# Attention and expert layers on one core: second sequence's projection interleaved with the first maxima, v projected behind q and k, the maxima split in one go

## What was changed

The first sequence's four chunks are projected for q and k alone, then its v. The second sequence's four chunks are projected in pieces between the pairs of the first 44 maxima. In this stretch the score banks are fixed (3 to 6), the projection has banks 0 to 2. The second sequence's products with sine of the one half and cosine of the other go to GpSimd, fed by a ScalarE copy that adds the bias. v is copied by ScalarE without its bias, which is added to the normed outputs instead. The `largest` operations follow each other behind the last maximum of a half, and the "M" event comes one step later.

```diff
-    S_LEAD, M_LAG, PV_LAG = 12, 4, 2
+    S_LEAD, M_LAG, PV_LAG = 12, 5, 2
...
-    def opening():
-        for n in range(0, PER_HALF + S_LEAD, 2):
-            one, two = maxima(n), maxima(n + 1)
-            yield from (one[0], two[0], one[1], two[1])
-            yield from one[2:] + two[2:]
+    N_FRONT = PER_HALF + S_LEAD
+    def front_events():
+        units = iter(range(0, N_FRONT, 2))
+        def two():
+            n = next(units)
+            one, two = maxima(n), maxima(n + 1)
+            return [one[0], two[0], one[1], two[1]] + one[2:] + two[2:]
+        for c in range(NCB, NC):
+            for o in range(2):
+                yield ("A", c, o)
+                yield from two()
+                yield ("B", c, o)
+                yield from two()
+                yield ("V", c, o)
+                if o == 0 or c % 2:
+                    yield from two()
...
     def bank_of(event):
+        if event[0] == "M" and event[1] == 0:
+            return 7
+        if event[0] == "S" and event[1] < N_FRONT:
+            return 3 + 2 * (event[1] % 2) + event[2]
         return BANKS[turns[event] % 7]
...
 SyncE
+            for c in range(NCB, NC):
+                written(c, 0)
+                written(c, 1)
+                if c == NC - 1:
+                    max_rows_out(0)
...
 GpSimd
+            def rotated(c, o):
...
+                if c >= NCB:
+                    pool.wait_ge(s_bev, 2 * (c - NCB) + o + 1)
+                    nc.gpsimd.tensor_tensor(turned[:, o, 1], rot[:, o, 1], cos_sb[:, 1, cols], ALU.mult)
+                    nc.gpsimd.tensor_tensor(turned[:, o, 2], rot[:, o, 1], cos_sb[:, 0, cols], ALU.mult)
+                nc.gpsimd.tensor_tensor(rot[:, o, 0], turned[:, o, 0], turned[:, o, 1], ALU.subtract)
+                nc.gpsimd.tensor_tensor(rot[:, o, 1], turned[:, o, 2], turned[:, o, 3], ALU.add)
+            def low(c, o): ...   # rot less its high part, into stage
             for c in range(NC):
+                rotated(c, 0)
+                if c > NCB:
+                    low(c - 1, 1)
+                rotated(c, 1)
+                if c >= NCB:
+                    low(c, 0)
+            low(NC - 1, 1)
...
 TensorE
+            for event in front_events():
+                if event[0] == "S":
+                    max_scores(event)
+                elif event[0] == "M":
+                    max_rows(event)
+                elif event[0] == "V":
+                    ...                       # two v tiles into bank 2
+                else:
+                    ...                       # A: first halves, bank 0; B: second halves, bank 1
+                    project(c, o, kind == "B", banks[kind == "B"])
...
 ScalarE
+            for event in front_events():
+                if event[0] == "B":
+                    nc.scalar.activation(rot[:, o, 1], banks[1], ACT.Identity, bias=...)
+                    ...                       # high parts
+                elif event[0] == "V":
+                    for u in (2 * o, 2 * o + 1):
+                        put_values(c, u, banks[2][:, u % 2 * D:(u % 2 + 1) * D])
...
 VectorE
+            for event in front_events():
+                if event[0] == "A":
+                    rotate(c, o, banks[0:2], [four[0], four[3]])
+                elif event[0] == "S" and event[2] == 1:
+                    largest_of(event)
...
-                    if pending:
-                        largest(*pending.pop(0))
-                    if n % PER_HALF == PER_HALF - 1:
-                        pending = [(half, k) for k in range(3)]
-                elif event[0] == "M":
-                    while pending:
-                        largest(*pending.pop(0))
+                if n % PER_HALF == PER_HALF - 1:
+                    largest(half)             # reduce, copy, subtract, one behind the other
...
+                nc.vector.tensor_scalar(piece_at(k), piece_at(k), bv_sb[:, 1:2], None, ALU.add)
```

More of the change, by code:

```diff
@@ L98, in program @@
     stage_at = kq_at + 4 * 2 * S
[L99 to L101 removed]
+    stage = nc.alloc_sbuf_tensor_at("stage", [P, 2, 2, 2, QC], f32r, offset=stage_at)
+    front = arena[:, 2 * 2 * S:]
+    xt_sb = carve(front, NCB, DC, QC)
     wqk_sb = carve(front, DC, 4, P)
     wv_sb = carve(front, DC, D)
[L104 to L105 removed]
+    assert at[0] <= 4 * 4 * QC
     v_flat = v_all[:, :, :, :, :].rearrange("p g t h c -> p (g t h c)")
@@ L229, in maxima @@
         return out
-    def opening():
-        for n in range(0, PER_HALF + S_LEAD, 2):
-            one, two = maxima(n), maxima(n + 1)
-            yield from (one[0], two[0], one[1], two[1])
-            yield from one[2:] + two[2:]
+    N_FRONT = PER_HALF + S_LEAD
[3 more added lines that the diff above has]
+            n = next(units)
+            one, two = maxima(n), maxima(n + 1)
+            return [one[0], two[0], one[1], two[1]] + one[2:] + two[2:]
[8 more added lines that the diff above has]
+                    yield from two()
+        assert next(units, None) is None
     def of_step(g):
-        first, second = [maxima(PER_HALF + S_LEAD + 2 * g + k) for k in range(2)]
+        first, second = [maxima(N_FRONT + 2 * g + k) for k in range(2)]
         cut = [[x for x in m if x[0] == "S"] for m in (first, second)]
@@ L288, in s_place, with pair_rows @@
         return half, i // 4, i // 2 % 2, 1 - i % 2
+    def pair_rows(p, o, h, r):
+        b, hp = divmod(p, PPB)
+        row, hl = HD * (HPP * hp + h), ((0, 1, 0), (0, 0, 1))[o][r]
+        at_row = RW * h + HD * r
+        return kq[at_row:at_row + HD, p % 2, o, :].bitcast(f32), qkd[o, hl, row:row + HD, S * b:S * (b + 1)]
     def piece_half(k):
@@ L311, in _ @@
             sp.dma_start(bqk_sb[:, :], b_qk).then_inc(s_const, 16)
[L312 to L317, removed]
+            load_table(0)
@@ L318, in _ @@
+            for c in range(1, NCB):
+                load_x(c)
+                load_table(c)
+            sp.dma_start(wv_sb, w_v).then_inc(s_wv, 16)
+            sp.dma_start(bv_sb[:, :], b_v).then_inc(s_bvl, 16)
             sp.dma_start(bo_sb[:, :], b_o).then_inc(s_bol, 16)
             def written(c, o):
-                sp.wait_ge(s_lok if o else s_loq, c + 1)
+                sp.wait_ge(s_lo[o], c + 1)
                 for hl in range(2):
                     sp.dma_start(qkd[o, hl, :, c * QC:(c + 1) * QC].rearrange("(p a) t -> p a t", a=2),
-                                 stage[:, c % 2, o, hl].bitcast(f32)).then_inc(s_out2[c % 2], 16)
+                                 stage[:, o, hl].bitcast(f32)).then_inc(s_out2[o], 16)
@@ L327, in load_pair @@
             def load_pair(p):
[L329 to L336, removed]
@@ L338, in _, with max_rows_out @@
-            for c in range(NC):
+                for o, h, r in ((o, h, r) for o in range(2) for h in range(HPP) for r in range(3)):
+                    dst, src = pair_rows(p, o, h, r)
+                    sp.dma_start(dst, src).then_inc(s_kq[p % 2], 16)
+            def max_rows_out(half):
+                p, qh = divmod(half, 2)
+                sp.wait_ge(s_aread, a_turn["M", half] + 1)
+                sp.dma_start(md[half % 2], mrow[:, half % 2].bitcast(f32)).then_inc(s_md, 16)
+                sp.wait_ge(s_md, 16 * (half + 1))
+                for h in range(HPP):
+                    sp.dma_start(kq[RW * h + ROWS:RW * h + ROWS + 2, p % 2, 0, QH * qh:QH * (qh + 1)].bitcast(f32),
+                                 md[half % 2, 16 * h:16 * (h + 1)].rearrange("(l t) j -> l (t j)", l=2)).then_inc(s_m, 16)
@@ L339, in _ @@
+            for c in range(NCB):
                 written(c, 0)
                 written(c, 1)
[L341 to L349, removed]
@@ L350, in _ @@
-            for i in range(2):
-                sp.wait_ge(s_out2[i], 16 * 4 * (NC // 2))
+            for c in range(NCB, NCB + 2):
+                sp.wait_ge(s_pvv, 4 * (c - NCB + 1))
+                load_x(c)
+            for o in range(2):
+                sp.wait_ge(s_out2[o], 32 * NCB)
+            sp.wait_ge(s_kones, 2)
+            for h, r in ((h, r) for h in range(HPP) for r in range(3)):
+                dst, src = pair_rows(0, 0, h, r)
+                sp.dma_start(dst, src).then_inc(s_kq[0], 16)
@@ L353, in place @@
+            for c in range(NCB + 2, NC):
+                sp.wait_ge(s_pvv, 4 * (c - NCB + 1))
+                load_x(c)
+            for c in range(NCB, NC):
[3 more added lines that the diff above has]
+                    max_rows_out(0)
+            for o in range(2):
+                sp.wait_ge(s_out2[o], 32 * NC)
             def place(half):
@@ L537, in _ @@
-            for i in range(2):
-                pool.wait_ge(s_out2[i], 16 * 4 * (NC // 2))
+            nc.gpsimd.memset(v_all[:, :, :, :, HD:VW], 1.0).then_inc(s_ones, 1)
+            def rotated(c, o):
+                pool.wait_ge(s_mul, 2 * c + o + 1)
+                if c:
+                    pool.wait_ge(s_hi, 2 * (c - 1) + o + 1)
+                    pool.wait_ge(s_lo[o], c)
+                if c >= NCB:
```

(184 more changed lines are left out.)

101 lines of the change are left out of this document (34 added, 67 removed).

## The computation

```python
x = L0_attn_x                                   # [2, 2048, 256] float32
q, k, v = (heads(x @ w.T + b) for w, b in ...)  # 16 heads of 16
q = q * cos + rotate_half(q) * sin
k = k * cos + rotate_half(k) * sin
attn = softmax(q @ k.T / sqrt(16), axis=-1)
x = layernorm(x + (attn @ v) @ wo.T + bo)
gate = softmax of the 3 largest of x @ Wg       # 12 experts
y = sum over the 3 experts of gate * (gelu(x @ Wup + bup) @ Wdown + bdown)
out = layernorm(x + y)
```

## Baseline

| what | value |
|---|---|
| median of 3 runs | 2673.73 us (2659.04 to 2700.14) |
| the profiled execution's own time | 2626.97 us |
| its span | 2625.2 us |
| TensorE busy | 2361.5 us, 90% of the span |
| VectorE busy | 2135.2 us, 81% |
| ScalarE busy | 1763.1 us, 67% |
| GpSimd busy | 401.8 us, 15% |
| mean granted TensorE clock | 0.879 |

### Profiler output for the unedited kernel

One profiled execution on the slowest core, in us unless ns is written; L12 is line 12 of the kernel. 1 busy time (PEld: TensorE's weight loads), 2 busy tenths in 40 slices (PEclk: granted clock), 3 DMA queues, 4 the chain that ended last, 5 costly groups with the idle time before them and its releaser, 6 DMA issues.

```text
span 2625.2 us, 52071 instructions
## 1 busy us (share of the span) xinstructions
PE 2361.5 (90%) x18912; PEld 1370.8 (52%) x18912; DVE 2135.2 (81%) x3347; ACT 1763.1 (67%) x3383; POOL 401.8 (15%) x292
## 2 busy tenths in 40 slices
PE   7789999989999899999889999772799999999993
PEld 4433333323333333333323333362699999999993
DVE  4598978978789879898789995365688888888885
ACT  1128867857678668787658887521678787878781
POOL 4510000000000000000030000067122222322222
PEclk9859978978799879898779998865799999999996
DMA  5520210111122024022022010035455455546335
GB/s 197 180 41 6 34 29 18 22 30 22 18 30 34 6 30 98 6 34 30 6 30 34 14 26 6 13 131 171 134 160 133 117 131 160 136 116 161 78 57 142
DMA packets 111086, 185.14 MB, mean 71 GB/s; under 512 B 24144, under 2 KB 83792, under 8 KB 101712
## 3 DMA queue, kind: packets, MB, share of 16 engines
q1 hardware_dynamic: 89040, 154.26, 23.3%
q0 software_dynamic: 21888, 28.72, 5.9%
HBM read 191.85 MB, written 58.17 MB: 95 GB/s over the span
## 4 chain that ended last, share of the span: by engine, by line
PE 57%; DVE 31%; POOL 5%; issue 3%; ACT 2%; DMA 1%; SPq 0%; POOLq 0%; DVEq 0%; ACTq 0%
DVE mpart L981 22%; PE ring L672 15%; PE pv_bank L688 13%; PE ring L788 13%; PE ring L769 7%; PE pv_bank L769 7%; POOL slots L576 3%; DVE mpart L984 2%; DVE mpart L985 2%; DVE den L969 2%; PE ring L754 1%; DVE products L930 1%; ACT part L825 1%; ACT probs L844 1%; POOL rotated L532 1%
## 5 line engine op out<-in xcount | busy, mean ns | idle before, releaser
L844 ACT ACTIVATE probs<-ring 128x512 f32<-128x512 f32 x2048 | 1112.1, 595 | 339.7 <-PE ring L672 229.2
L981 DVE TENSOR_REDUCE mpart<-ring 128x2 f32<-128x1024 f32 x877 | 1069.1, 1223 | 165.4 <-PE ring L650 162.6
L672 PE MATMUL ring<-kq 50*128 50x512 f32 x2048 | 820.9, 483 | 27.4 <-DVE mpart L981 24.8
L650 PE MATMUL ring<-kq 48*128 48x512 f32 x2048 | 829.2, 496 | 14.6 <-DVE products L930 7.4
L688 PE MATMUL pv_bank<-probs,v_all 128*32 128x256 f32 x8192 | 723.8, 429 | 5.7 <-ACT part L825 5.7
L672 PEld LDWEIGHTS ring<-kq 50*128 50x128 f32 x2048 | 332.8, 203 | 514.0 <-DVE mpart L981 272.4
L788 PE MATMUL ring<-x_r,w_r 128*128 128x256 f32 x2880 | 403.0, 287 | 5.9 <-DVE w_r L1130 4.4
L688 PEld LDWEIGHTS pv_bank<-probs,v_all 128*32 128x32 f32 x8192 | 168.5, 112 | 413.6 <-issue 255.8
L788 PEld LDWEIGHTS ring<-x_r,w_r 128*128 128x128 f32 x2880 | 370.3, 194 | 6.5 <-issue 4.6
L650 PEld LDWEIGHTS ring<-kq 48*128 48x128 f32 x2048 | 336.9, 208 | 38.3 <-DVE mpart L981 26.1
L892 ACT ACTIVATE arena<-ring,bup_sb 128x256 f32<-128x256 f32 x480 | 244.8, 510 | 132.5 <-PE ring L788 130.3
(11 more groups left out here) (133 smaller groups left out, 1517.2 us busy)
## 6 DMA issues: line engine op xcount, KB each, us to landing
v_all<-w_exp SPq DMA_DIRECT2D x120, 1024.0 KB
kq<-turned SPq DMA_DIRECT2D x192, 128.0 KB, 5.9
turned<-stage SPq DMA_DIRECT2D x32, 512.0 KB, 3.9
arena<-slots SPq DMA_DIRECT2D x60, 264.0 KB, 3.2
bdn_sb<-b_exp SPq DMA_DIRECT2D x60, 128.0 KB, 2.1
arena<-x_t SPq DMA_DIRECT2D x8, 512.0 KB, 5.2
attn<-part SPq DMA_DIRECT2D x128, 32.0 KB, 2.3
den<-part SPq DMA_DIRECT2D x128, 32.0 KB, 2.3
```

The lines of the kernel that those rows point to most:

```text
L650: last = nc.tensor.matmul(dst, kq[rows, p % 2, 0, q_at:q_at + P], kq[rows, p % 2, 1, k_at:k_at + QC], start=True, stop=True)
L672: nc.tensor.matmul(dst, kq[rows, p % 2, 1, kt * P:(kt + 1) * P], kq[rows, p % 2, 0, q_at:q_at + QC], start=True, stop=True).then_inc(s_afu ...
L844: nc.scalar.activation(probs[:, g % 4, i, :], bank, ACT.Exp, scale=float(1.0 / np.sqrt(HD))).then_inc(s_aread, 1)
L981: nc.vector.tensor_reduce(two, ring[:, low:high + 1, :], X, ALU.max).then_inc(s_wread, 1)
```

## On the chip

New time over old: 0.9467, so faster.

| what | before | after |
|---|---|---|
| median of 10 runs | 2662.7 us (2636.59 to 2700.14) | 2516.41 us (2499.94 to 2531.35) |
| ratio | | 0.9467, 95% interval 0.9418 to 0.9517 |
| profiled execution: time, span | 2626.97, 2625.2 us | 2523.59, 2521.8 us |
| mean granted TensorE clock | 0.879 | 0.913 |
| first matmul of the maxima starts | 126.1 us | 72.7 us |

What follows compares the result with a forecast made beforehand. VectorE's work, nearly matched by GpSimd's, was to bound the new front, and TensorE's waits for VectorE's split were to go in attention: 28 + 35 - 3 = 60 us, from 2674 to 2614 us, 8 chances in 10 for 2572 to 2656.

Steps and rivals of the forecast that it cites:

- the two places: The front before attention, 28 us to be gained, and the maxima's hand-over in each half of attention, 35 us.
- a busier TensorE may be granted less clock, so I keep 35 us.: Attention: of 51 us of removed waits only 35 us counted, for less granted clock and a nearly full VectorE.
- The hand-over: Each half of attention: TensorE's 1.64 us wait for VectorE's last split goes in 31 later halves, 51 us, 35 kept.
- VectorE's three dependent operations: Attention: the split in one go makes VectorE pay a little for three operations in a row; no separate size.
- The front: Before attention: one sequence projected first, maxima start earlier, steps start near 154 us instead of 182, 28 us gained.
- The dense stretch: Front: maxima interleaved with the second sequence's projection, from about 64 us to near 142 us.
- the hole behind it: Front, after the maxima: last tensor passes GpSimd and is written before the maxima's rows go out, 12 us more.
- 64, 66 and 10 us: Front: start of the maxima, VectorE's work on 44 maxima and 16 products, and its waits at pair boundaries.
- The end: Behind attention: the bias added to the normed outputs costs about 3 us.
- The slower side: Front at half clock: TensorE bounds the interleaved stretch, about 122 us, steps near 197 us, 2690 us; slower: 0.03.

## Looking back

### Why the prediction was wrong

The direction and the two places were right; the time was not. Forecast were 60 us less, 2614 us, at least 2572 us; measured were 146 us less, 2516.4 us.

**The main cause of the outcome** is a wait of TensorE of about 1.5 us (mean 1.58 us), once in each half of attention, for the split of the maxima on VectorE. Behind it the granted clock fell to 1.2 GHz in 14 of 31 cases and stayed there for 205 us in all, at 0.43 us lost for each; at six of the others it was at half already. With the turning of the maxima one step later and nothing else changed, the kernel took 2509.3 us, ratio 0.950; the whole change took 2516.4 us, ratio 0.947.

**The step that failed: "a busier TensorE may be granted less clock, so I keep 35 us."** The hand-over was rightly found to be the larger part, and its wait rightly read as 1.6 us, 51 us in 31 halves (49.1 us were there in the profile, and 41 us of them went). 16 us of that were then taken off for the clock and for VectorE's three dependent operations. VectorE's part was real, 0.25 us a half or 8 us in all: with the turning one step later a half at full clock took 40.5 us with the split in one go and 40.25 us without. The clock went the other way: standing still cost clock, and steadier work kept it. Attention's clock rose from 0.88 to 0.92, its half-clock time fell from 368 to 219 us, and attention became 90.2 us shorter instead of 35. Halves that differed only in their time at half clock lost 0.43 us for each us of it, so 149 us less are 64 us. The halves at full clock went from 41.4 to 40.5 us, which is 27 us in 31; that is the wait by itself, less VectorE's part. The kernel before with the wait merely filled by useless matmuls came to 2563.6 us (ratio 0.971, interval 0.955 to 0.987), its attention 73.7 us shorter, although its halves at full clock were 0.3 us longer. That shows the clock's share by itself. The trace of the kernel before already held the sign: 14 of the 20 falls of its clock in attention stood 1.2 to 1.9 us behind such a wait.

The page "TensorE: Matmul & The Clock Gate" of the Trainium skill, section "Part 1: The HAM clock gate", calls the low clock the default and says that "activity releases the throttle". By that rule the removal of a wait would help the clock and not cost it, and the trace agrees: in the changed kernel, with its waits at the turning under 0.4 us, no fall stood behind one.

**The front: 28 us forecast, 15.5 us found.** The dense stretch was forecast as about 78 us and took 76 us (74 to 150 us), and the hole behind it was forecast as 12 us and took 11 us. Two terms were mis-sized. The maxima started at 73 us, not 64: the rows of q and k needed 17 us to come back from device memory, beside four loads of 512 KB. And the first step before stood at 176.4 us, not 182; a row that begins at 180 us cannot show it. The forecast's own terms for the maxima's end, 64, 66 and 10 us, add up to 140 us and not to its 142. In the times the front is hard to find: the change without its hand-over in attention gave 0.989, with an interval of 0.973 to 1.005.

**The end: 3 us forecast, 2.3 us found** between the last multiplication with v and the last store.

**The slower side**, an interleaved stretch bound by TensorE at half clock, did not come: it ran at 0.92 and 0.93 in the stretches from 75 and 125 us.

**The rest between 103 and 146 us.** The profiled pair differs by 103 us, the medians by 146 us. Runs of the kernel before spread with their clock: 2700.76 us at 0.849 and 2620.77 us at 0.881 on one chip. The profiled one, at 0.879 and 2626.97 us, was among those that lost least. So a trace of one execution understated what the falls cost in the typical run.

**What stays open** is a part of the cost of the split in one go beside the later turning. Alone it gives 2536.8 us. Beside the later turning it costs 8 us by the halves at full clock, and it went with 40 us more at half clock, mostly behind reciprocals, and with medians 14 to 18 us longer, within the intervals; no run shows whether that part is its doing. Open too is why a wait of the same length is followed by a fall at some turnings and not at others, and how long a fall will last.

### What to carry to other kernels

Put a dependent operation of TensorE far enough behind the instruction that feeds it that the result lies ready on arrival; a wait of 1.5 us, repeated once per block of 47 us, cost far more here by the clock that fell behind it (205 us at 0.43 us each, 88 us) than by itself (1.1 us in each of 31 blocks, 34 us, by the kernel in which the later turning alone removed it). When the clock's row is under 1.00, look at what TensorE did just ahead of each fall, and price a wait as its own length plus what each half-clock us behind it costs, here 0.43 us. To part the two, compare blocks of the same work that ran wholly at full clock: within a kernel all but the last agreed to 0.15 us, so they showed a difference of 0.25 us between kernels, which the medians could not. Whether a wait costs clock can be tested by filling it with matmuls whose result is overwritten.

### What was not expected of the hardware

- Extra matmuls made the kernel faster: 186 of 512 columns, 57.9 us busy, and a median of 2563.6 us instead of 2670.5 us (ratio 0.971).
- A stop of 1.5 us was enough for a fall, though not each time: 14 of the 31 turnings had one, and at six more the clock was at half already. The clock then stayed at half for 3 to 31 us, and a busy TensorE did not end it at once (30.00 of 30 us busy at 0.50 in the stretch from 343.5 us).
- The falls that are left stand by the reciprocals of the softmax sums. In the changed kernel's timeline one of them holds VectorE for 3.34 us, TensorE stands still for 2.66 us behind it, and the clock is at half from 482 us on. No run here took that away.

```profile
477.34 3.34 DVE L1089 RECIPROCAL den<-den 128x512 f32<-128x512 f32 x1
...
481.81 0.65 PE L733 MATMUL ring<-kq 50*128 50x512 f32 x1 [2.66 <-DVE mpart L1098]
```

```profile
471.00:481.50 10.50, 8.15 (x82) 2.89 (x80) 10.48 (x9) 7.60 (x14) 0.00 (x0) 1.00 0.00 1
482.50:498.50 16.00, 14.22 (x83) 4.51 (x81) 12.61 (x13) 7.44 (x15) 5.21 (x2) 0.50 0.01 3
```
